# Second attention in steps of four key tiles, first output projection with stationary weights, bias additions moved

**Profiler page.** How to read it: one execution, slowest core, us unless ns; L and a number is a source line. 1 busy time by engine, 2 the same in 40 slices (tenths; PEclk the granted TensorE clock), 3 DMA queues, 4 the chain that set the end, 5 groups by cost and what they waited for, 6 DMA issues and landing times.

```text
span 751.2 us, 16670 instructions
## 1 busy us (share of the span) xinstructions
PE 695.1 (93%) x6179; PEld 513.0 (68%) x6179; DVE 437.9 (58%) x949; ACT 343.1 (46%) x515; POOL 241.0 (32%) x209
## 2 busy tenths in 40 slices
PE   4979899899899599999999999999999999998795
PEld 3459789898566335777777777777777787555342
DVE  3365546302555687666666666666766677224877
ACT  2325444410355222565556556655665556331252
POOL 3122212000161020654555545555545540000222
PEclk9989989779799665999999999999999999995898
DMA  9627767400049502677767777677776772200000
GB/s 241 214 93 252 242 216 274 174 1 1 0 120 271 131 0 67 161 212 208 199 165 220 196 214 203 163 223 205 211 196 172 212 181 45 87 1 0 1 0 24
DMA packets 40298, 108.86 MB, mean 145 GB/s; under 512 B 6669, under 2 KB 8250, under 8 KB 40266
## 3 DMA queue, kind: packets, MB, share of 16 engines
q1 hardware_dynamic: 33354, 83.26, 42.2%
q0 software_dynamic: 6912, 25.17, 8.7%
HBM read 82.63 MB, written 25.72 MB: 144 GB/s over the span
## 4 chain that ended last, share of the span: by engine, by line
PE 83%; DVE 7%; DMA 5%; ACT 2%; issue 1%; SPq 1%; ACTq 0%
PE bank L827 13%; PE bank L807 12%; PE wide L820 11%; PE wide L635 7%; PE wide L735 7%; PE wide L731 7%; PE bank L677 4%; PE wide L948 3%; PE bank L621 3%; DMA ctxn<-in_ctxn 3%; PE bank L814 2%; DVE mx L1397 2%; PE bank L608 2%; PE bank L696 2%; PE bank L703 2%; PE wide L711 2%
## 5 line engine op out<-in xcount | busy, mean ns | idle before, releaser
L1397 DVE TENSOR_REDUCE mx<-bank 112x1 f32<-112x512 f32 x384 | 237.9, 682 | 110.3 <-PE bank L807 110.1
L1091 ACT ACTIVATE p<-wide 128x896 f32<-128x896 f32 x192 | 165.9, 916 | 64.9 <-PE wide L820 62.4
L807 PE MATMUL bank<-kstack,qm 97*112 97x512 f32 x384 | 165.1, 480 | 2.1 <-DVE q L1391 1.4
L820 PEld LDWEIGHTS wide<-qs,kstack 128*128 128x128 f32 x768 | 114.3, 194 | 17.4 <-ACT p L1091 3.7
L820 PE MATMUL wide<-qs,kstack 128*128 128x224 f32 x768 | 116.9, 277 | 1.6 <-ACT p L1091 1.6
L827 PE MATMUL bank<-p,V 128*32 128x168 f32 (+1 forms) x2304 | 111.0, 298 | 0.5 <-ACT p L1091 0.3
L827 PEld LDWEIGHTS bank<-p,V 128*32 128x32 f32 x2304 | 78.8, 109 | 32.2 <-issue 21.6
L807 PEld LDWEIGHTS bank<-kstack,qm 97*112 97x112 f32 x384 | 68.1, 186 | 34.6 <-issue 21.4
L519 POOL TENSOR_TENSOR k<-kf,zero 128x512 fp32r<-128x512 f32 x40 | 41.5, 1038 | 148.8 <-ACT kf L1097 148.8
L635 PE MATMUL wide<-p0T,ctxn 108*128 108x64 f32 x448 | 61.2, 301 | 5.8 <-DMA ctxn<-in_ctxn 3.4
L635 PEld LDWEIGHTS wide<-p0T,ctxn 108*128 108x128 f32 x448 | 58.9, 215 | 9.1 <-issue 9.1
(11 more groups left out here) (173 smaller groups left out, 804.8 us busy)
## 6 DMA issues: line engine op xcount, KB each, us to landing
kstack<-k_rows SPq DMA_DIRECT2D x144, 256.0 KB
ctxT<-in_ctxT SPq DMA_DIRECT2D x32, 768.0 KB, 5.6
k_rows<-k POOLq DMA_DIRECT2D x48, 512.0 KB, 3.4
ctxn<-in_ctxn SPq DMA_DIRECT2D x16, 756.0 KB
w<-in_w SPq DMA_DIRECT2D x3, 512.0 KB
f<-in_f SPq DMA_DIRECT2D x2, 768.0 KB
kstack<-mask_rows SPq DMA_DIRECT2D x48, 8.0 KB
qs<-negmT SPq DMA_DIRECT2D x48, 1.0 KB
```

Source lines behind the costliest of these rows:

```text
L807: pe.matmul(psum[0:PQ, :], q, kstack[s][0:MAX_ROW, pair // 2, c * 512:(c + 1) * 512], start=True, stop=True).then_inc(m1_done, 1)
L820: mm = pe.matmul(wide[slot][:, g // 2, (g % 2) * QCOLS:(g % 2 + 1) * QCOLS], kstack[s][:, g, t * P:(t + 1) * P], qs[s][:, g, :, :], start= ...
L1091: nc.scalar.activation(p1[t % 4][:, :, :], wide[slot][:, :, 0:2 * QCOLS], ACT.Exp, scale=SCALE1).then_inc(exp1_done, 1)
L1397: nc.vector.tensor_reduce(mx3[:, pair, c:c + 1], MB[m % 3][0:PQ, :], AX, ALU.max).then_inc(m1_kept, 1)
```

**Old kernel.**

| What | Value |
|---|---|
| median of 3 runs | 754.66 us |
| the profiled execution, its own time | 752.85 us |
| its span in the trace | 751.2 us |
| TensorE busy | 695.1 us, 93% of the span |
| VectorE, ScalarE, GpSimd busy | 437.9, 343.1, 241.0 us |
| granted TensorE clock, mean of the span | 0.926 |
| granted clock, 235 to 300 us | 0.68 |
| granted clock, 310 to 650 us | 1.00 |
| TensorE on the chain that ended last | 83% |

**Task.**

```python
# stage 1: 16 heads of 64; query i sees only the context rows j with j % 56 == i
# stage 2: a mixture of 8 experts, the best 2 of them weighted
# stage 3: 16 heads of 8 over all 1500 rows, with a mask
x = x + tanh(g_xattn[0]) * (attention0(layernorm(x), ctx) @ Wout0 + bout0)
x = x + tanh(g_ffn[0])   * experts0(layernorm(x))
x = x + tanh(g_xattn[1]) * (attention1(layernorm(x), ctx, mask) @ Wout1 + bout1)
x = x + tanh(g_ffn[1])   * experts1(layernorm(x))      # 12 experts, the best 3, twice
# attention1, one head: softmax(q @ k.T * 8**-0.5 + mask) @ v, with q, k and v projected from x and ctx with biases
```

**Change tried.** The second attention takes its 12 tiles in three steps of four, with six buffers of exponentials. A step issues, four times, two maxima and the scores of one tile; then the value products of four tiles; then a projection of keys and one of values. The first output projection holds each head's weights and streams 512 or 384 tokens, copies the transposed sum to SBUF and turns it back. The biases, times their gates, are added to x on GpSimd ahead of both projections, and the one-row matmuls fall away.

```diff
-STEPS = KT // 2
+STEPS = KT // 4
+RING = 6
@@ sync
+            sp.dma_start(out_bias[:, :, :].rearrange("p a d -> p (a d)"), a["rows"][:, 0:2 * D].to_broadcast([P, 2 * D])).then_inc(small_loaded, 16)
@@ gpsimd
+            def add_bias(which):
+                nc.gpsimd.tensor_tensor(x[:, :, :], x[:, :, :], out_bias[:, which:which + 1, :].to_broadcast([P, NT, D]), ALU.add).then_inc(bias_added, 1)
+            nc.gpsimd.tensor_tensor(out_bias[:, :, :], out_bias[:, :, :], tg[:, 0:4:2].unsqueeze(2).to_broadcast([P, 2, D]), ALU.mult).then_inc(bias_gated, 1)
...
                 split_keys(b + SLOTS, 2, b * KC + 1)
-                expand(qm[s], b + SLOTS, qm_done)
                 if more:
                     split_keys(b + SLOTS + 1, 0, b * KC + 2)
-                expand(qs[1 - s], b + 1, qs_done)
-                if more:
                     split_keys(b + SLOTS + 1, 1, b * KC + 3)
+                    expand(qm[1 - s], b + SLOTS + 1, qm_done)
+                    expand(qs[s], b + SLOTS, qs_done)
@@ tensor, first output projection
-            for j, (t0, nt) in enumerate(HALVES):
+            def project0(j, heads):
+                t0, nt = HALVES[j]
+                for h in heads:
+                    mm = pe.matmul(PS[j][:, 0:nt * P], M[:, h, :], qk_v[:, h, t0 * P:(t0 + nt) * P], start=(h == 0), stop=(h == H - 1))
+                return mm
+            def turn_output(j):
+                t0, nt = HALVES[j]
+                pe.wait_ge(oT0_kept, j + 1)
                 for t in range(nt):
-                    dst = PS[j][:, t * P:(t + 1) * P]
-                    for h in range(H):
-                        pe.matmul(dst, qk_v[:, h, (t0 + t) * P:(t0 + t + 1) * P], M[:, h, :], start=(h == 0), stop=False)
-                    mm = add_row(dst, rows[:, 0:D], D)
+                    mm = pe.transpose(PS[2 + j][:, t * P:(t + 1) * P], oT[:, (t0 + t) * P:(t0 + t + 1) * P], ident[:, :])
                 mm.then_inc(o_done, 1)
+            project0(0, range(H)).then_inc(oT0_done, 1)
+            project0(1, range(H // 4))
+            turn_output(0)
+            project0(1, range(H // 4, H)).then_inc(oT0_done, 1)
+            turn_output(1)
@@ tensor, second attention
                 for u in range(STEPS):
-                    t0, slot = 2 * u, u % 2
-                    next_maxima(u, (0, 1))
-                    pe.wait_ge(exp1_done, b * KT + t0 + 2)
-                    next_scores(t0 + 2, slot)
-                    next_maxima(u, (2,))
...
-                    next_scores(t0 + 3, 1 - slot)
-                    next_maxima(u, (3,))
+                    t0 = 4 * u
+                    for k in range(4):
+                        next_maxima(8 * u + 2 * k)
...
+                        next_scores(t0 + 2 + k)
                     if u == 0:
                         pe.wait_ge(pv_bank_free, b + 1)
-                    values1(s, t0)
-                    values1(s, t0 + 1)
+                    for k in range(4):
+                        values1(s, t0 + k)
                     if not last:
-                        pe.wait_ge(exp1_done, b * KT + t0 + 3)
-                        psum = wide[slot][:, 0, :]
                         if u == 0:
-                            keys(s, 2, psum)
-                        elif u % 2 == 1:
-                            values(s, u // 2, psum)
+                            pe.wait_ge(exp1_done, b * KT + t0 + 5)
+                            keys(s, 2, wide[0][:, 0, :])
                         elif more:
...
-                            keys(1 - s, u // 2 - 1, psum)
+                            keys(1 - s, u - 1, wide[0][:, 0, :])
+                        pe.wait_ge(exp1_done, b * KT + t0 + 6)
+                        values(s, u, wide[1][:, 0, :])
@@ tensor, second output projection
-                    pe.matmul(dst, oT[:, (t0 + t) * P:(t0 + t + 1) * P], wo1[:, :], start=True, stop=False)
-                    mm = add_row(dst, rows[:, D:2 * D], D)
+                    mm = pe.matmul(dst, oT[:, (t0 + t) * P:(t0 + t + 1) * P], wo1[:, :], start=True, stop=True)
@@ scalar
+            for j, (t0, nt) in enumerate(HALVES):
+                act.wait_ge(oT0_done, j + 1)
+                nc.scalar.copy(oT[:, t0 * P:(t0 + nt) * P], PS[j][:, 0:nt * P]).then_inc(oT0_kept, 1)
```

More of the change, by code:

```diff
@@ L142, in build @@
         oT = sb("oT", [P, TOK])
+        out_bias = sb("out_bias", [P, 2, D])
         bcol = sb("bcol", [P, 2])
@@ L214, in build @@
         V = [sb(f"V{s}", [P, KT, VW], scope=two) for s in range(SLOTS)]
-        p1 = [sb(f"p1_{s}", [P, 2, 2 * QCOLS], scope=two) for s in range(4)]
+        p1 = [sb(f"p1_{s}", [P, 2, 2 * QCOLS], scope=two) for s in range(RING)]
         kf = [sb(f"kf{c}", [P, 512], scope=two) for c in range(KC)]
@@ L274, in build @@
         o_done = sem("o_done")
+        oT0_done, oT0_kept = sem("oT0_done"), sem("oT0_kept")
+        bias_gated, bias_added = sem("bias_gated"), sem("bias_added")
         x_new = sem("x_new")
@@ L484, in _ @@
                 pool.wait_ge(qk_kept[e], H)
+            def add_bias(which):
+                nc.gpsimd.tensor_tensor(x[:, :, :], x[:, :, :], out_bias[:, which:which + 1, :].to_broadcast([P, NT, D]), ALU.add).then_inc(bias_added, 1)
+            pool.wait_ge(ac_bank_free, 3)
+            nc.gpsimd.tensor_tensor(out_bias[:, :, :], out_bias[:, :, :], tg[:, 0:4:2].unsqueeze(2).to_broadcast([P, 2, D]), ALU.mult).then_inc(bias_gated, 1)
+            pool.wait_ge(bias_gated, 1)
+            pool.wait_ge(xn_done, 2)
+            add_bias(0)
             with pool.Fori(0, B // SLOTS - 1) as i:
@@ L530, in expand @@
                                         ALU.mult).then_inc(signal, 1)
-            pool.wait_ge(small_loaded, 176)
+            pool.wait_ge(small_loaded, 192)
             pool.wait_ge(q1_kept, HG)
@@ L539, in _ @@
             pool.wait_ge(q2_kept, 2 * HG)
+            pool.wait_ge(xn_done, 6)
+            add_bias(1)
+            expand(qs[1], 1, qs_done)
+            pool.wait_ge(m1_done, NM)
+            expand(qm[0], SLOTS, qm_done)
             def body1(i, s, more):
@@ L824, in values1 @@
             def values1(s, t):
-                p = p1[t % 4][:, :, :].rearrange("p a c -> p (a c)")
+                p = p1[t % RING][:, :, :].rearrange("p a c -> p (a c)")
                 for g, (head, cnt, row, col) in enumerate(PGROUPS):
@@ L838, in _ @@
             pe.wait_ge(qs_done, 1)
-            scores1(0, 0, 1)
-            scores1(0, 1, 0)
+            scores1(0, 0, 0)
+            scores1(0, 1, 1)
             def body1(i, s, more, last):
@@ L845, in body1, with next_maxima, next_scores @@
                 final = last and s == 1
[L847 to L854, removed]
+                def next_maxima(n):
+                    for j in (n, n + 1):
+                        if j < NM - FIRST_MAX:
+                            if not final:
+                                maximum(b + 1, 1 - s, i + s, FIRST_MAX + j)
+                        elif not last:
+                            maximum(b + SLOTS, s, i + 1, j - (NM - FIRST_MAX))
+                def next_scores(t):
                     if t < KT:
-                        scores1(s, t, slot)
+                        scores1(s, t, t % 2)
                     elif not final:
@@ L860, in next_scores @@
                             pe.wait_ge(qs_done, b + 2)
-                        scores1(1 - s, t - KT, slot)
+                        scores1(1 - s, t - KT, t % 2)
                 for u in range(STEPS):
-                    t0, slot = 2 * u, u % 2
-                    next_maxima(u, (0, 1))
-                    pe.wait_ge(exp1_done, b * KT + t0 + 2)
-                    next_scores(t0 + 2, slot)
-                    next_maxima(u, (2,))
[L869 to L877, removed]
@@ L878, in body1 @@
-                    next_scores(t0 + 3, 1 - slot)
-                    next_maxima(u, (3,))
+                    t0 = 4 * u
+                    for k in range(4):
+                        next_maxima(8 * u + 2 * k)
+                        if k == 0:
+                            pe.wait_ge(exp1_done, b * KT + t0 + 1)
+                            if not last and (more or u < 2):
+                                pe.wait_ge(k1_kept, (b + 2) * KC + 2 + u)
+                        elif k == 1:
+                            pe.wait_ge(exp1_done, b * KT + t0 + 2)
+                            if u == 0:
+                                pe.wait_ge(v_kept, (b + (1 if final else 2)) * KC)
+                            elif not last:
+                                pe.wait_ge(v_kept, (b + 2) * KC + u)
+                        else:
+                            pe.wait_ge(exp1_done, b * KT + t0 + k + 1)
+                        next_scores(t0 + 2 + k)
@@ L891, in body1 @@
                         elif more:
-                            if u == 2:
+                            pe.wait_ge(exp1_done, b * KT + t0 + 5)
+                            if u == 1:
```

(48 more changed lines are left out.)

**Effect.** Change in run time: +2.5%.

The kernel after took 775.36 us, the median of 4 runs (766.27 to 778.27), against 754.63 us for the kernel before (749.75 to 756.07, 4 runs). One run of the kernel after, 778.27 us, counts as slow (over 1.5% above the fastest) and is left out of the ratio, which is 1.0252, 95% interval 1.0195 to 1.0309.

The account below looks back on a forecast made before the run. TensorE was taken as the limit across the second attention, with a burst of maxima waiting for VectorE's reductions. Sum: 754.7 + 12.5 - 3.3 - 1.2 = 762.7 us; predicted 762 us, range 742 to 771.

Parts of the forecast that it names:

- the stall of 0.7 to 0.8 us: Second attention, burst of eight maxima: the eighth matmul waits for five reductions, starting at 3.7 us instead of about 3.0.
- plus 0.3 us on each of 42 steps, plus 12.5 us: Second attention's loop: the wait for reductions outweighs the switches saved, adding 0.3 us per four-tile step, 12.5 us in all.
- the switches saved: Second attention's loop: one of two sets of switches between kinds of matmul goes, saving an estimated 0.4 us per four-tile step.
- The 0.24 us of idle weight load: Before the value products weight loads stood idle 0.24 us; with smaller gaps around the projections, a switch set was estimated at 0.4.
- The first projection, forecast at minus 3.3 us: First output projection: from 30.0 us with bias rows to 26.7 us with wider matmuls, transposes back and one exposed copy.
- The second projection, forecast at minus 1.2 us: Second output projection: its bias rows give back some 1.2 us more.
- The exponentials keep up: Second attention's loop: the exponentials keep pace with the new order, with no time added for them.
- The way to the other side: Second attention: reductions' wait falls into TensorE's existing gaps, only switches count, minus 0.4 on 42 steps, 733 us; faster 0.28.

**Why the forecast had the sign right and the size wrong.**

**The main cause.** The change put eight row maxima, where there had been four, between two blocks of value products, with three PSUM banks for VectorE to free. Reductions in a row start 0.60 us apart and maximum matmuls 0.23 us, so TensorE runs out of free banks and waits. This is shown from both sides: with the reductions halved and all else kept, the loop of the second attention fell from 397.5 to 376.3 us and the kernel from 775.36 to 743.37 us, and its short steps took 7.6 us in place of 8.31; the same halving in the kernel before left its pace at 7.92 us for four tiles. With the two projections and the biases changed and the loop left as it was, the kernel took 749.71 us against 755.97 us for the kernel before beside it, so the loss isn't theirs. Outside of the loop both halved kernels also gained 5.7 us in the opening run of 36 maxima (21.4 to 15.7 us), which is as long before the change as after it.

**The direction.** The forecast was slower, 762 us in a range of 742 to 771; it came out slower, at 775.36, outside of the range and with nearly three times the forecast loss. It said that the eighth maximum of a step would have to wait for the fifth reduction until 3.7 us into the step, where it would come at 3.0 us unhindered. Its weights were loaded at 3.65 us (449.51 less 445.86), 0.06 us after the end of the fifth reduction in practically every step, and with halved reductions at 3.03 us. The length of a plain step was implied at 8.2 to 8.3 us, 7.5 and the stall of 0.7 to 0.8 us, and measured at 8.31 us. The mechanism was right.

**The step that failed: "plus 0.3 us on each of 42 steps, plus 12.5 us".** This is the term for the loop, the stall in the burst less the switches saved. It measured 22.8 us (374.7 to 397.5 us). It was too small for two reasons. A plain step lost 0.39 us and not 0.3, 16.4 us on 42 steps: 0.3 was the low end of the forecast's own figures (0.7 to 0.8 less 0.4), and joining two rounds into one saved 0.3 us (7.92 to 7.6) and not 0.4. The 0.24 us of idle weight load, from which the 0.4 was estimated, is no price of a switch: before the change the same gap stands between loads behind other long matmuls, and after it in front of the value projection (`L770`), where the weight shape stays 128x128. Four tiles of value products in one block took 2.03 us, two blocks of two tiles 2.16 us. And one thing was left out: the negation of a sample's maxima, two short instructions of 0.18 and 0.21 us with a wait before them, moved from the end of a round, where VectorE was free, into the middle of a burst, where TensorE waits for VectorE. It made every third step 8.75 us, 14 times 0.44 = 6.2 us. With the negation moved behind the burst those steps took 8.31 us and the loop 5.2 us less. The two parts, 16.4 and 6.2 us, together are 22.6 us.

**The first projection, forecast at minus 3.3 us.** From its first matmul to the experts it took 38.8 us against 38.4. Two things were overlooked. The two copies that the new form needs were put on ScalarE ahead of both square roots, so that the first half's normalisation waited for 7.7 us, with a table load of 1.28 us in that time, and could no longer run beneath the second half's matmuls. And the forecast priced all matmuls as at the upper clock (0.86 us for 512 columns), where the first six records, half a matmul each, started 0.85 us or more apart and not 0.43. With the first root put between the copies the stretch took 35.4 us. With the low-clock time taken off as an estimate, it is 37.0 us before, 35.9 us with the change as made and 33.6 us with the root moved: minus 3.4 us. In the other traces it is 35.9 us with this change, four times, and 36.6 us without it. So the sum of engine times was right, the order of ScalarE's queue cost 2.3 us, and the longer time at the lower clock 1.5 us.

**The second projection, forecast at minus 1.2 us,** gave 2.8 us (12.4 to 9.6). In the kernel before TensorE worked without a gap from the first of these matmuls to the transposes, 7.55 us later, so all seven bias rows were on the path: four of 0.41 us and, with the clock at its lower level from 677 us on, three of 0.72 us, 3.8 us together. After the change VectorE's normalisation of the first half ends last there, so that not all of it came back.

**"The exponentials keep up"** held for the change as made, where VectorE's wait gives ScalarE time. It does not hold for every order of four tiles: with five maxima among the scores and three behind the value products, the maxima hardly waited for VectorE, and the scores waited for the exponentials for 0.42 and 0.19 us, at 8.09 us a step; the kernel took 761.38 us.

**The way to the other side,** 733 us if only the switches counted, would have needed steps of 7.5 us. Such steps exist (7.6 us with halved reductions), but three limits lie above them: the reductions at 8.31 us, the exponentials at 8.09 us with the maxima spread (by the waits, not by a run with shorter ones), and with halved reductions the loads of `kstack`, which held the mean at 7.98 us.

The account closes: 22.8 + 0.4 - 2.8 = 20.4 us, and the spans of the two traces differ by 20.5 us. Against the forecast the loop was 10.3 us worse and the first projection 3.7 us, and the second projection 1.6 us better: 12.4 us of the 12.7 us between 762.7 and 775.36 us.

The Trainium skill, "VectorE: DVE Perf Modes", section "The perf-mode tier table", gives a reduction no mode above 1x. The Trainium skill, "VectorE: DVE Perf Modes", section "Specifications", gives VectorE's clock as 0.96 GHz. An estimate from both, at one element a cycle, is 0.27 us for 256 elements. The traces agree to within 4%: reductions of 512 elements in a row start 0.60 us apart and those of 256 elements 0.34 us, 0.26 us less. The Trainium skill, "TensorEngine Tiling (Array Packing)", section "Key Properties", says that a change of tiling mode drains TensorE. The starts are consistent with a small price of it: the first value product, whose weights are 32 columns wide, starts 0.32 us behind the last maximum before the change and 0.20 us behind the last score after it, where a score starts 0.23 us behind a maximum and 0.11 us behind a score, so 0.09 us more in both kernels. The change met that price once in four tiles and not once in two.

**What to carry to other kernels.**

An engine at 60% of the time of a loop can still be its limit, if its work is bunched: when a round of work is made longer, count for each engine what falls due within the burst, against the number of buffers between the two engines, and not over the round. Small instructions of the slower engine cost their full length once they stand inside such a burst; behind it they cost nothing here. A copy that a cheaper form of a product needs is cheap only in the right place of its engine's queue: look at what stands behind it, a table load included.

**What the runs showed of the hardware that was not expected.**

The executions of one kernel differed by more than its loops did. In all eight traces the opening maxima took either 21.4 or, with halved reductions, 15.7 us, and two pairs of tiles took 7.92 us in all three kernels with the old loop; but the time from the start of the program to the first output projection was between 152.7 and 161.2 us, though every kernel does much the same work there. So a difference of a few microseconds between two kernels is read from the stretch in which they differ, and not from the whole time of one execution. What makes the first 155 us vary was not tried.

In a row, reductions of 256 elements out of PSUM started 0.34 us apart and those of 512 elements 0.60 us apart. An estimate from the two, 0.34 less 0.26, leaves only 0.08 us that doesn't depend on the length, though one reduction alone lasts 0.42 or 0.68 us: each starts 0.08 us before the one before it ends.

The clock took a different share of the first projection in each execution. In all eight traces it was at its lower level when the projection began, after 1.0 us in which TensorE stood idle, and it rose 2.8 to 5.8 us later, while TensorE worked without a gap. An estimate that takes half of that time off brings the five traces of one form, which took 37.7 to 38.8 us to the experts, all to 35.9 us.
